# Norm and transposes of batches 4 to 7 moved from the first group's stage to the second's, with a different split of the relu pieces there

## What was changed

In group 0's stage, VectorE no longer does the affine step, PReLU, statistics and scaling of batches 4 to 7; it does them in group 1's stage, after sets 0, 1 and 3. TensorE's four transposes of these batches move from between the two stages to after set 6 of group 1's stage, into PSUM bank 3 instead of 5, and ScalarE saves them after its set 8 there instead of set 0. `linear_part` of group 1 is then one run of matmuls, with no wait for the saved transposes inside. In group 1's stage ScalarE takes four of the eight pieces in set 14 alone, three in all others; before, it took four in sets 4, 9 and 14.

```diff
--- before.py
+++ after.py
@@ -181,7 +181,7 @@
         CONV_BANK = (4, 5, 0, 4)
         SUM_BANK = (3, 5, 5)
         SUM_OF = (0, 1, 1, 2, 2)
-        XT_BANK = (1, 7, 5, 7, 7)
+        XT_BANK = (1, 7, 3, 7, 7)
         XW_BANK, XW_AT = 4, (0, 2 * NH, T, T + 4 * NH, T)
 
         def conv_psum(load):
@@ -244,7 +244,7 @@
         PIECES = [(g, b) for g in range(TQ) for b in range(BG)]
 
         def act_pieces(S, k):
-            four = k in (1, 2, 4, 5, 7, 8, 10, 11, 13, 14) if S == 0 else k in (4, 9, 14)
+            four = k in (1, 2, 4, 5, 7, 8, 10, 11, 13, 14) if S == 0 else k in ((14,) if S == 1 else (4, 9, 14))
             return ((0, 1), (1, 1), (2, 1), (3, 1)) if four else ((0, 1), (2, 1), (3, 1))
 
 
@@ -467,7 +467,7 @@
                             exps(S - 1, k // 2)
                         if k in (6, 8, 10, 12):
                             save_at(S - 1, k // 2 - 3)
-                    if S == 1 and k == 0:
+                    if S == 1 and k == 8:
                         save_xt(2)
                     if S == 2 and k == 8:
                         save_xt(3)
@@ -869,19 +869,8 @@
                             norm_scale(1)
                             dve.wait_ge(conv_saved, 3)
                             conv_stats(2, slice(8, 16))
-                        if k == 9:
-                            affine(2, 0)
-                            affine(2, 1)
-                        if k == 10:
-                            affine(2, 2)
-                            prelu(2, 0)
                         if k == 11:
                             conv_deviation(2)
-                            prelu(2, 1)
-                        if k == 12:
-                            norm_stats(2)
-                            norm_aggregate(2)
-                            norm_scale(2)
                         if k == 13:
                             save_xw(1)
                             save_xw(0)
@@ -907,6 +896,19 @@
                             save_v(S, 1, (side(S, 1), side(S, 2)), 0)
                         if k == 15:
                             save_v(S, 0, (side(S, 0), side(S, 3)), 1)
+
+                    if S == 1:
+                        if k == 0:
+                            affine(2, 0)
+                            affine(2, 1)
+                            affine(2, 2)
+                        if k == 1:
+                            prelu(2, 0)
+                            prelu(2, 1)
+                            norm_stats(2)
+                            norm_aggregate(2)
+                        if k == 3:
+                            norm_scale(2)
 
                     for n in (3, 4):
                         if S == 2 * n - 5:
@@ -1277,13 +1279,13 @@
                             pe.wait_ge(o_saved, S)
                             pe.wait_ge(at_ready, 4 * S)
                             project_v(S, 0, (side(S, 0), side(S, 3)))
-                    if S in (2, 4):
+                    if S in (1, 2, 4):
                         if k == 6:
                             pe.wait_ge(e_ready, 4 * S)
                             transpose_x(S // 2 + 2)
                         if k == 7:
                             pe.wait_ge(neg_x_ready[S // 2 + 2], 2)
-                        if k == 11:
+                        if k == 11 and S > 1:
                             weigh_x(S // 2 + 2)
                     if S == 2 and k == 11:
                         weigh_x(2)
@@ -1320,11 +1322,8 @@
                     pe.wait_ge(xw_ready[1], 1)
                     linear_part(1, (0, 1))
                     pe.wait_ge(conv_var[2], 1)
-                    transpose_x(2)
                     pe.wait_ge(q_ready, 6)
-                    linear_part(1, (4, 5, 6, 7))
-                    pe.wait_ge(neg_x_ready[2], 2)
-                    linear_part(1, (2, 3))
+                    linear_part(1, (4, 2, 5, 3, 6, 7))
                 elif S + 1 < NG:
                     pe.wait_ge(v_ready, 2 * S + 2)
                     linear_part(S + 1, (0, 4, 1, 5, 2, 6, 3, 7))
```

## What the kernel has to compute

```python
h = _L0_tok_ref(x, ...)                  # conv, per-batch norm, prelu -> (16, 128, 64)
h = h + attn(_layernorm(h))              # 8 heads of width 64
h = h + moe(_layernorm(h))               # 6 experts, top 2

# attn, for every batch:
v = x @ wqv_w.T + wqv_b                  # q, vf, vb
k = x[:, :, None, :] * wk
a[s, t, h] = -sum_w |q[s, h, w] - k[t, h, w]| / sqrt(64)
a = softmax over s (with one more row of zeros)
o = sum_h (a @ vf + a.T @ vb);  y = (o * sigmoid(1.702 o)) @ fanin_w.T + fanin_b;  return x + y
```

## Baseline

| what | value |
|---|---|
| median of 3 runs | 673.55 us (673.36 to 675.3) |
| the profiled execution: its time, its span | 675.38 us, 673.6 us |
| busy over the span: TensorE, VectorE, ScalarE | 643.7 us (96%), 554.6 us (82%), 531.6 us (79%) |
| chain that ended last: TensorE, ScalarE, VectorE | 63%, 27%, 8% |
| `distances`: one set of 64 matmuls | 3.59 us |
| `linear_part` of a later group, 16 records together (at 180.07 us) | 1.93 us |
| the VectorE records of lines 583 to 618 for batches 4 to 7, between 75.1 and 90.7 us, added up (0.98 + 0.42 x 4 + 0.60 + 0.38 + 0.17 + 1.11) | 4.92 us |
| the three ScalarE records that save the transposes of batches 4 to 7, at 106.84 us (0.60 and two that take 0.77 together) | ends at 108.10 us |

### Its profile

One profiled execution on the slowest core, in us unless ns is written; L12 is line 12 of the kernel. 1 busy time (PEld: TensorE's weight loads), 2 busy tenths in 40 slices (PEclk: granted clock), 3 DMA queues, 4 the chain that ended last, 5 costly groups with the idle time before them and its releaser, 6 DMA issues.

```text
span 673.6 us, 21769 instructions
## 1 busy us (share of the span) xinstructions
PE 643.7 (96%) x9776; PEld 392.7 (58%) x9776; DVE 554.6 (82%) x1070; ACT 531.6 (79%) x785; POOL 19.5 (3%) x22
## 2 busy tenths in 40 slices
PE   6899999989999999999999999999999999995997
PEld 5656566555555556555665555655556466653765
DVE  3767999979998889979996899899978898874552
ACT  1587978997799769987998789977995799944452
POOL 1001020000100000000100000001000000010000
PEclk9999999999999999999999999999999999996896
DMA  5000000000000000000000000000000000000000
GB/s 214 1 1 3 2 2 2 2 2 2 3 2 3 2 2 2 2 2 2 2 3 2 2 3 2 2 2 3 2 2 2 2 2 2 3 2 0 2 17 17
DMA packets 3500, 5.51 MB, mean 8 GB/s; under 512 B 2256, under 2 KB 2768, under 8 KB 3280
## 3 DMA queue, kind: packets, MB, share of 16 engines
q1 hardware_dynamic: 2976, 2.73, 1.3%
q10 hardware_dynamic: 432, 1.40, 0.6%
HBM read 3.60 MB, written 0.52 MB: 6 GB/s over the span
## 4 chain that ended last, share of the span: by engine, by line
PE 63%; ACT 27%; DVE 8%; issue 1%; DMA 1%; POOL 0%; SPq 0%; DVEq 0%; ACTq 0%; POOLq 0%
PE ps L1071 42%; ACT D L327 21%; PE ps L1091 4%; DVE D L328 3%; ACT A L382 3%; PE ps L1046 3%; PE ps L1054 3%; PE ps L1061 2%; PE ps L1010 2%; PE ps L1194 2%; PE ps L1079 1%; ACT AT L388 1%; PE ps L1145 1%; DMA xc<-x_t 1%; PE ps L1157 1%
## 5 line engine op out<-in xcount | busy, mean ns | idle before, releaser
L1071 PE MATMUL ps<-D,hot 128*32 128x256 f32 x8192 | 463.4, 381 | 4.1 <-DVE D L328 2.5
L1071 PEld LDWEIGHTS ps<-D,hot 128*32 128x32 f32 x8192 | 257.9, 110 | 192.8 <-issue 27.7
L327 ACT ACTIVATE D<-qn,neg_x 128x1024 f32<-128x1024 f32 x211 | 224.6, 1145 | 28.8 <-PE ps L1071 28.7
L327 ACT ACTIVATE D<-xc,neg_x 128x1024 f32<-128x1024 f32 x204 | 218.8, 1158 | 29.2 <-PE ps L1071 22.0
L328 DVE TENSOR_SCALAR D<-xc,neg_x 128x1024 f32<-128x1024 f32 x308 | 208.4, 748 | 3.1 <-PE ps L1071 2.4
L328 DVE TENSOR_SCALAR D<-qn,neg_x 128x1024 f32<-128x1024 f32 x301 | 203.6, 747 | 4.6 <-PE ps L1071 4.1
L382 ACT ACTIVATE A<-ps,neg_xw 128x128 f32<-128x128 f32 x128 | 45.1, 374 | 10.7 <-PE ps L1071 10.6
L702 DVE TENSOR_TENSOR V<-ps,row 128x512 f32<-128x512 f32 x32 | 20.6, 685 | 13.3 <-PE ps L1054 13.2
L1091 PE MATMUL ps<-AT,V 128*64 128x128 f32 x256 | 27.6, 295 | 0.3 <-ACT AT L388 0.3
L382 ACT ACTIVATION_READ_ACCUMULATOR A<-ps,neg_xw 128x1 f32 x128 | 27.5, 215 | 0.0
L1079 PE MATMUL ps<-const,A 128*128 128x128 f32 x128 | 22.7, 305 | 4.1 <-DVE A L687 4.1
(11 more groups left out here) (143 smaller groups left out, 348.9 us busy)
## 6 DMA issues: line engine op xcount, KB each, us to landing
const<-cols SPq DMA_DIRECT2D x1, 1035.0 KB, 10.5
const<-cols ACTq DMA_DIRECT2D x1, 640.0 KB, 6.4
xc<-x_t SPq DMA_DIRECT2D x1, 520.0 KB, 8.9
row<-rows ACTq DMA_DIRECT2D x1, 512.0 KB, 7.8
out<-D SPq DMA_DIRECT2D x4, 128.0 KB, 2.0
xc<-x_t SPq DMA_DIRECT2D x2, 130.0 KB, 6.7
xc<-x_t SPq DMA_DIRECT2D x1, 260.0 KB, 8.2
row<-rows ACTq DMA_DIRECT2D x1, 213.0 KB, 4.6
```

Source lines behind the costliest of these rows:

```text
L327: return nc.scalar.activation(dst, qn[S % 2][:, :, b, :], ACT.Relu, bias=minus_x)
L1071: ins = nc.tensor.matmul(R(S)[32 * g:32 * g + 32, hd, :], hot[:, hd, at:at + 32], D[:, n % SLOTS, g, hd * GC:(hd + 1) * GC], start=False, ...
```

## Timing with the edit

The kernel now needs 0.55% less time.

| | median | runs |
|---|---|---|
| before | 673.6 us | 6 (673.17 to 675.3) |
| with the change | 669.78 us | 6 (668.54 to 671.55) |

The ratio is 0.9945, with a 95% interval of 0.9926 to 0.9963: faster by 0.55%, some 3.7 us. It was forecast at 670.8 us.

What follows compares the result with a forecast made beforehand. TensorE was taken to bound group 0's stage and ScalarE to pace group 1's first half. Following the sets, set 9 starts at 147.0 instead of 149.8 us, so 673.55 - 2.8 = 670.8 us, between 668.8 and 673.0 us.

Steps and rivals of the forecast that it cites:

- the seam: Between group 0's and group 1's stages: linear part as one run, 2.2 us less, 0.6 us of it back as transposes.
- VectorE's relief: Group 0's stage: taking 4.92 us of norm and a 1.20 us wait from VectorE gives some 0.2 us by itself.
- the earlier fill of group 1: End of group 0's stage: VectorE and ScalarE merely fill group 1's first set about 3 us earlier.
- ScalarE paces the first half: Group 1's stage: ScalarE set the first half's pace; it now has two pieces less (2.1 us) and an earlier start.
- About 1.2 us of waiting for VectorE in sets 4 and 5: Group 1's stage: TensorE waits about 1.2 us for VectorE in sets 4 and 5, hardly any at ScalarE's copy.
- VectorE as the limit of the whole first half: Group 1's first half: VectorE's 6.3 us cost some 3.5 us more, about 674.3 us; chance of slower 0.07.
- Later stages only shift: From group 1's set 9 on: TensorE saturated, VectorE keeps its lead, later stages shift by 2.8 us.

## Looking back

### Why the prediction was right, and where its reasons were not

The prediction of 670.8 us (668.8 to 673.0) held: the kernel took 669.78 us. The main cause of the gain is the norm moved out of group 0's stage. It lets VectorE copy group 1's second half of q 3.35 us earlier, and ScalarE, which paced TensorE through the first nine sets of group 1, starts that much earlier. This is read on the stretch of TensorE's timeline from the transposes of batches 2 and 3, in the middle of group 0's stage, to the projection after set 8 of group 1. With transposes and norm moved and the old split of pieces this stretch is 3.76 us shorter than before, all of what the whole change gives; with the transposes alone it was 0.41 us shorter, and the time did not change (ratio 1.0009). In both of these ScalarE worked for the same 44.45 us without a wait, from its first piece of group 1 to the copy of scores that the projection waits for. The new split is a weaker substitute: with the transposes moved and the norm left in place it gave 2.50 us.

The number held in part by luck: of the 2.8 us forecast, 2.2 us were put down to the seam, TensorE's linear part between the two stages, which by itself gave 0.41 us.

- *Group 0's stage is bound by TensorE, so VectorE's relief gives almost nothing there, some 0.2 us.* Right for that stage: it shrank by 0.26 us once the 1.6 us of the clock are set aside. As a judgement on the relief it was the step that failed. The prediction named the earlier fill of group 1 by 3 us, passed it by with "merely", and later set ScalarE's earlier start beside the two pieces without a price of its own; but that start is worth 3.35 us where the old split is kept, and 1.26 us where ScalarE has two pieces less.
- *The gain starts at the seam, 2.2 us.* The seam did shrink by 2.10 us, but this was not the gain: with the transposes moved alone the seam shrank just as much, and TensorE lost 1.68 us of it again in sets 0 to 8, waiting 2.69 us for one copy of ScalarE. Without the moved norm the seam was worth 0.41 us with the old split and 0.42 us with the new one, as much as the 0.42 us that ScalarE had waited for the transposes.
- *ScalarE paces the first half, and two pieces less spare it 2.1 us.* The pacing was right, and so was the price: the split alone shortened the stretch by 2.08 us in the trace (the medians show 0.6 us). But in the full change the two pieces are worth nothing: with the old split put back the stretch took the same 66.11 us. TensorE then waited 0.60 us for ScalarE's copy; with the new split it waited 0.68 us for VectorE, which has one piece more in set 4. The two reliefs overlap; the prediction let both into one sum and did not ask which of them was enough.
- *About 1.2 us of waiting for VectorE in sets 4 and 5.* The mechanism was right, the size too large: 0.68 us at set 4, and 0.85 us of idle TensorE from group 1's first set to the projection. This is the term of the sum that was mis-sized: from group 1's first set to its set 9 the forecast was 0.6 us less than before, and 1.40 us less were measured. TensorE's idle time there fell from 2.81 to 0.85 us, and its work rose by 0.56 us. Waiting makes up about 0.35 us of the difference from the forecast; the prediction gives no terms for the rest. With 0.26 us from group 0's stage, which the sum left out, the trace shows 0.26 + 2.10 + 1.40 = 3.76 us against 2.8 us forecast.
- *VectorE as the limit of the whole first half, ending at 674.3 us.* This came true in part. VectorE did become the fullest engine there (37.65 of 38.09 us), and the chain that ended last runs through it from its copy of q, at 98.19 us, up to set 5. But that copy came 3.35 us earlier than before, and from set 5 on TensorE itself is the limit. This part of the chain of the kernel after, in order of time (start, us, what), shows VectorE handing over to TensorE:

```profile
121.22 0.69 DVE A L687
121.91 3.33 DVE D L328 x5
125.24 0.04 issue
125.28 3.66 PE ps L1073 x64
```

- *Later stages only shift.* Right: from the projection to the next linear part every kernel took 31.29 or 31.30 us, and at 538 us of the kernel before the lead was still the same within 0.06 us.

The Trainium skill (ScalarE: Activation LUTs, What ACT_TABLE_LOAD costs) gives an activation with a bias pointer about 280 ns + 0.833 ns for each element of a partition, and says that successive ones overlap by about 93 ns; an estimate from that page is 1.04 us for 1024 elements. The traces agree: with the transposes moved and the norm left in place, the two pieces taken from ScalarE were worth 2.09 us, 1.045 us each.

The Trainium skill (Perfetto Trace Analysis, Optimization Strategy) advises that the most-contended engine can change between regimes of a kernel and that gaps are to be followed to what blocks them within the regime. The traces here agree: over the whole span VectorE was busier than ScalarE (82% against 79%), but in the 39.49 us that mattered ScalarE was busy 39.46 us and VectorE 34.25, and giving VectorE two more pieces there, with nothing else changed, shortened it to 37.40 us.

### What to carry to other kernels

Where one engine paces a stretch, ask first when it starts and what starts it: 3.35 us came from work that was taken out ahead of one copy, in a stage where that work itself cost TensorE only 0.26 us. Time saved on an engine that then waits for the pacing one is not saved (2.1 us at the seam gave 0.41), and two reliefs of the same engine do not add up once the first has moved the limit elsewhere (2.09 us of pieces gave nothing behind the earlier start). Test the parts of such a change in pairs, since a part can look useless alone (the seam) or worth its full price alone and nothing beside another (the split).

### What the runs showed of the hardware

In some executions a stretch of TensorE's clock falls to half right at group 0's first set. Windows of the profiled execution of before, then of after, in the same place (the third value from the end is the granted clock):

```profile
32.00:34.00 2.00, 2.00 (x24) 1.13 (x20) 2.00 (x4) 2.00 (x3) 0.00 (x0) 0.50 0.03 8
31.00:36.50 5.50, 5.29 (x66) 2.82 (x66) 5.50 (x15) 5.50 (x6) 0.00 (x0) 0.69 0.01 3
```

```profile
32.00:34.00 2.00, 2.00 (x44) 1.42 (x38) 2.00 (x4) 2.00 (x3) 0.00 (x0) 1.00 0.04 8
31.00:36.50 5.50, 5.29 (x80) 3.10 (x84) 5.50 (x15) 5.50 (x6) 0.00 (x0) 1.00 0.02 3
```

In the kernel before the granted clock was 0.50 (1.2 GHz) in a part of the first set, against 1.00 (2.4 GHz) with the change, and the set's 64 matmuls took 5.29 us in place of 3.66: 1.63 us. TensorE had stood idle for 2.28 us ahead of it in the kernel before and for 1.93 us in the kernel after. The idle time does not decide it alone: of the four runs that took the change apart, two show the longer first set (4.96 us with the transposes alone, 5.34 us with the old split in the change) and two do not (3.66 us), though TensorE had stood idle for 2.71 and 2.59 us ahead in these two. The three longer first sets are those of the kernels with the old split, the three others those with the new one; with one profile for each kernel it is not shown whether that is chance. That runs of one kernel differ is shown: with the split alone the mean granted clock was 0.979 in the runs at 671.2 and 671.4 us and 0.974 to 0.977 in those near 673.0 and 674.8 us. The start differs too: with the transposes alone the first set began at 29.47 us, in the five other profiles between 31.01 and 31.24 us.

A single run against a single run can thus be off by 1.63 us, close to half of the 3.76 us found here. From the matmuls right behind the first set to the transposes of batches 2 and 3 all six profiles agree within 0.01 us (42.39 or 42.40 us). The Trainium skill (TensorE: Matmul & The Clock Gate, What's actually happening) states that the clock has these two levels and that the same kernel can differ from run to run in how many of its matmuls run at the lower one; the traces agree on the levels (0.50 and 1.00), and the mean clocks of the runs with the split alone (0.974 to 0.982) agree with the second.
